# The end of FFN 0: order of the last output tile's sums, the next inputs and the residual rows, with two banks for selected columns

### What is the reference?

```python
x = x + attention_0(layernorm(x))
x = x + ffn_0(layernorm(x))          # silu(x w1^T) * (x w2^T), then @ w3^T; NF4 weights, hidden 1376
x = x + attention_1(layernorm(x))
x = x + ffn_1(layernorm(x))
```

### Which lines change?

On TensorE, only the first three units of tile 2 are summed before the last units of tiles 0 and 1. Tile 3 is summed in one piece between the inputs of tiles 0 and 1, where it was cut into three pieces ahead of the inputs of tiles 0, 1 and 2. The matmul for the residual rows is a function of its own; it stands ahead of the transpositions for tiles 0, 1 and 3 and behind them for tile 2. Selected columns go to bank 6 for even tiles and bank 4 for odd ones. VectorE and ScalarE follow the new order, and ScalarE splits the four weight units first.

```diff
 def selected(m):
-    return bank[6][:, 0:DT * OWN].rearrange("p (k n) -> p k n", k=DT)
+    return bank[(6, 4)[m % 2]][:, 0:DT * OWN].rearrange("p (k n) -> p k n", k=DT)
...
 # VectorE
-for m in range(QT):
-    weights1.low(dve, m)
+def next_residual(m):
     dve.wait_ge(s_y, m + 1)
     dve.scalar_tensor_tensor(out=x2[:, m, :], in0=DOWN[m][:, :], scalar=1.0 / (WS0 * HS), in1=xres[:, m, :],
                              op0=ALU.mult, op1=ALU.add).then_inc(s_x2, 1)
     dve.wait_ge(s_x2, m + 1)
     norm2.stats(dve, [m])
     norm2.apply(dve, m)
-    if m:
-        split_next(m - 1)
-split_next(QT - 1)
+
+weights1.low(dve, 0)
+weights1.low(dve, 1)
+next_residual(0)
+next_residual(1)
+weights1.low(dve, 2)
+next_residual(2)
+split_next(0)
+weights1.low(dve, 3)
+next_residual(3)
+for m in range(1, QT):
+    split_next(m)
...
 # TensorE
-down(2, range(0, LAST))
+down(2, range(0, 3))
+down(0, [LAST])
+down(1, [LAST])
+down(2, range(3, HT0))
+
+def residual_rows(m):
+    pe.wait_ge(s_x2, m + 1)
+    wait(pe, s_own, m // SHARE)
+    half = (m % SHARE) * OWN
+    pe.matmul(bank[7][half:half + OWN, :], select[:, :], x2[:, m, :], start=True, stop=True).then_inc(s_rows, 1)
 
 def next_input(m):
     wait(pe, norm2.s_lo, m - 1)
     norm2.transpose(pe, m, NEXT(m))
-    wait(pe, s_sello, m)
+    wait(pe, s_sello, m - 1)
     for k in range(DT):
         last = pe.matmul(selected(m)[:, k, :], xn[:, m, k * P:(k + 1) * P], select[:, :], start=True, stop=True)
     last.then_inc(s_sel, 1)
-    wait(pe, s_own, m // SHARE)
-    half = (m % SHARE) * OWN
-    pe.matmul(bank[7][half:half + OWN, :], select[:, :], x2[:, m, :], start=True, stop=True).then_inc(s_rows, 1)
-
-for m in range(QT - 1):
-    down(m, [LAST])
-for m, units in enumerate((range(0, 5), range(5, 10), range(10, HT0))):
-    down(QT - 1, units)
-    next_input(m)
-next_input(QT - 1)
+
+residual_rows(0)
+next_input(0)
+down(3, range(0, HT0))
+residual_rows(1)
+next_input(1)
+next_input(2)
+residual_rows(2)
+residual_rows(3)
+next_input(3)
...
 # ScalarE
-        if m % SHARE == SHARE - 1:
-            act.wait_ge(s_rows, m + 1)
-            act.activation(x2own[:, m // SHARE, :], bank[7][:, :], ACT.Copy).then_inc(s_own, 1)
-
-for m in range(QT):
-    weights1.high(act, m)
-    if m:
-        split_next(m - 1)
-split_next(QT - 1)
+
+def own_rows(t):
+    act.wait_ge(s_rows, SHARE * (t + 1))
+    act.activation(x2own[:, t, :], bank[7][:, :], ACT.Copy).then_inc(s_own, 1)
+
+for k in range(DT):
+    weights1.high(act, k)
+split_next(0)
+split_next(1)
+own_rows(0)
+split_next(2)
+own_rows(1)
+split_next(3)
 act.wait_ge(s_own, OT_)
```

### What did one profiled run look like?

The page is one execution under the profiler, slowest core; times in us unless marked ns, Lnnn a source line. Parts: engine busy times, 40 slices in busy tenths (PEclk is TensorE's granted clock), DMA queues, the critical chain, the costliest instruction groups (busy, mean ns, idle before and its releaser), DMA issues. The chain is left out here.

```text
span 571.1 us, 11255 instructions; the slowest of 8 cores (565.9 to 571.1 us)
## 1 busy us (share of the span) xinstructions
PE 449.4 (79%) x4604; PEld 224.4 (39%) x4604; DVE 411.9 (72%) x738; ACT 281.4 (49%) x361; POOL 123.8 (22%) x168
## 2 busy tenths in 40 slices
PE   3695778888189899999999999873637778769997
PEld 2352333323054344444444444433324444325544
DVE  6247988996787898888998843715886996357665
ACT  3332546645277787766967631314655557212110
POOL 3601323584200000000000000135098833000000
PEclk9997579979788999999999999958757677969999
DMA  8932000014001111011102011025443232000000
GB/s 244 272 77 77 20 2 3 2 6 78 1 2 38 38 41 31 9 38 39 39 2 51 9 56 29 28 82 146 157 157 130 88 111 76 2 0 1 1 19 18
DMA packets 29155, 31.70 MB, mean 56 GB/s; under 512 B 12848, under 2 KB 18608, under 8 KB 28848
## 3 DMA queue, kind: packets, MB, share of 16 engines
q1 hardware_dynamic: 28096, 30.30, 18.7%
q10 hardware_dynamic: 1008, 0.69, 0.5%
HBM read 26.63 MB, written 0.52 MB: 48 GB/s over the span
## 5 line engine op out<-in xcount | busy, mean ns | idle before, releaser
L1160 ACT ACTIVATE nf_sign<-nf_vn,nf_offset 128x1536 f16<-128x1536 f32 x70 | 107.3, 1572 | 2.1 <-PEq L509 2.0
L647 ACT ACTIVATE a_PT<-score 128x1024 f32<-128x1024 f32 (+2 forms) x80 | 64.7, 811 | 75.8 <-PE score L839 47.3
L673 DVE TENSOR_REDUCE a_Mx<-score 128x2 f32<-128x256 f32 (+2 forms) x96 | 79.6, 859 | 20.8 <-PE score L811 20.3
L1150 DVE TENSOR_SCALAR nf_over<-nf_vn 128x1536 f16<-128x1536 f32 x80 | 76.2, 952 | 0.0
L839 PE MATMUL score<-a_Qst,a_Kst 50*128 50x128 f16 (+5 forms) x256 | 34.5, 314 | 42.8 <-DMA a_Qst<-a_msp 18.5
L279 POOL TENSOR_TENSOR f_n_rstd<-f_n_ve,mhalf 128x1 f32<-128x1 f32 x8 | 5.1, 641 | 223.2 <-DVE f_n_ve L274 223.2
L1183 PE MATMUL score<-nf_over,nf_diag 64*64 64x512 f16 x320 | 31.9, 389 | 24.5 <-DVE nf_dq L1287 11.4
L1183 PE MATMUL score<-nf_sign,nf_diag 64*64 64x512 f16 x480 | 45.0, 388 | 0.0
L825 PE MATMUL score<-a_Kst,a_Qst 48*128 48x128 f16 (+2 forms) x192 | 34.1, 362 | 13.2 <-DMA a_Qst<-a_qs 8.7
L855 PE MATMUL turn<-a_PT,a_V 128*32 128x128 f32 (+5 forms) x512 | 41.8, 441 | 1.2 <-DVE a_msp L683 1.1
L560 POOL TENSOR_SCALAR_AFFINE_SELECT a_PT<-a_PT 128x256 f32<-128x256 f32 x64 | 29.8, 482 | 52.1 <-ACT a_PT L647 51.5
(11 more groups left out here) (229 smaller groups left out, 1067.7 us busy)
## 6 DMA issues: line engine op xcount, KB each, us to landing
nf_raw<-in_w SPq DMA_DIRECT2D x22, 256.0 KB, 3.9
dq_unit<-in_w SPq DMA_DIRECT2D x5, 1024.0 KB, 7.6
nf_w<-in_w SPq DMA_DIRECT2D x1, 2816.0 KB, 17.6
w_raw<-in_wqkv SPq DMA_DIRECT2D x4, 512.0 KB, 8.8
xres<-in_w SPq DMA_DIRECT2D x2, 1024.0 KB, 5.2
ao<-in_w SPq DMA_DIRECT2D x2, 1024.0 KB, 7.2
nf_vn<-in_wqkv SPq DMA_DIRECT2D x4, 384.0 KB, 4.1
a_Qst<-a_qs SPq DMA_DIRECT2D x21, 64.0 KB, 2.5
```

Source lines behind the costliest of these rows:

```text
L647: act.activation(PT[hh][:, :, chunk_at[c]:chunk_at[c] + chunk_n[c]], score[pair_of["T", s, hh, c]][:, :, 0:chunk_n[c]], ACT.Exp, scale=sca ...
L673: dve.tensor_reduce(Mx[:, u, :, e, qt], score[pair_of["S", g, hh, t]][:, :, s_at[qt]:s_at[qt] + KEYS * (qt + 1)], AX.X, ALU.max).then_inc( ...
L1150: dve.tensor_scalar(over[place % len(over)], unit.vn[i % 2][:, :], NF4_BOUNDS[k], first, ALU.is_le if k < ZERO else ALU.is_gt, ALU.mult).t ...
L1160: act.activation(signs[made % len(signs)], unit.vn[i % 2][:, :], ACT.Sign, scale=SIGN_LINES[n][0], bias=self.offset[:, n:n + 1]).then_inc( ...
```

### What were the times without the change?

| what | value |
|---|---|
| profiled execution, its own time | 574.12 us |
| span of the profile, slowest core (core 1) | 571.1 us |
| spans of the 8 cores | 565.9 to 571.1 us |
| TensorE busy over the span | 449.4 us (79%) |
| VectorE busy over the span | 411.9 us (72%) |
| granted clock, 342 to 366 us | 1.00 |
| granted clock, 366 to 372 us | 0.98 |
| granted clock, 372 to 377 and 377 to 384 us | 0.50 and 0.50 |
| granted clock, 384 to 390 us | 0.88 |
| TensorE busy, 360 to 366 us | 6.00 us |
| TensorE busy, 366 to 372 us | 3.59 us |

### What was predicted before the run?

TensorE bounds until tile 3's sums end, then the last tile's chain. From 366.62 us, two inputs of 2.4 us and evictions of 1.1 us end at 372.6 against 376.83, 4.2 us sooner: 570.8 us, range 568.6 to 572.8.

### Did it help?

Run time went down by 1.1%.

| | before | changed |
|---|---|---|
| device time, median of 10 runs each | 573.89 us (572.14 to 577.12) | 567.89 us (565.65 to 568.36) |
| profiled execution | 574.12 us | 567.20 us |
| spans of the 8 cores | 565.9 to 571.1 us | 558.9 to 565.5 us |
| start of the last `f_hT_lo` to the first matmul of attention 1 | 33.1 us on all cores | 27.8 us on all cores |
| from there to the first eviction of attention 1 | 5.0 to 5.3 us | 4.3 to 4.4 us |

The ratio is 0.9886, with a 95% interval of 0.9867 to 0.9906: 1.1% faster, which is 6.5 us on 573.89 (5.4 to 7.6); the medians lie 6.0 us apart and the means 6.5. The fourth row of the table is the measure for what follows. The last `f_hT_lo` comes before anything that the change moves, so the cores' different starts drop out of it.

A forecast was written before the change was run, and what follows sets the result against it.

The forecast's parts named there:

- the direction: Whole kernel: faster by over 0.2%, chance 0.92; within 0.2%, chance 0.05; slower, chance 0.03.
- the work left for TensorE: After tile 3's sums: two inputs remain from 366.62 us, 2.4 us each, without a gap at full clock, to 371.5 us.
- The tail behind TensorE: End of the block: last high and low evictions of selected columns add an estimated 1.1 us, to 372.6 us.
- the start of attention 1: Attention 1 still begins at half clock after an unchanged 3.65 us gap; the clock's rise can move a microsecond either way.
- The gain passed the barrier whole: Before attention 1: it starts behind a barrier with all its loads, so the 4.2 us gain should reach the end whole.
- The clock inside the block: Behind tile 3's sums: TensorE at full clock; before, the same row matmuls took 1.97 us instead of 1.07.
- the way to the slow side: Attention 1 and later gaps: some 10 us more at half speed, costing 5 us, ending near 576 us; slower: chance 0.03.

### Why the direction was right and the size too small

**The main cause.** The change removes an idle time of TensorE ahead of the last token tile's input, 2.41 us in the trace before, and with it a fall of TensorE's clock to 1.2 GHz. In the changed kernel the end of FFN 0, from the start of the last low fp16 part of the hidden units to the first matmul of attention 1, takes 27.8 us on every core, where it took 33.1. TensorE works without a gap and at 2.4 GHz to the end of the block. That is 5.3 us of the 6.5 us (5.4 to 7.6) that the whole kernel gained. Attention 1 then runs its query and key projections in 27.3 us on average over the cores, where it took 28.9, with less time at the lower clock; that is 1.6 us more. Together they make 6.9 us, within the interval.

**Idle time and clock are two prices, and runs part them.** With the idle time of the old order filled with 11 spare matmuls, the end of the block took 31.3 us in place of 33.1: the clock alone costs 1.8 us there. More lies at the start of attention 1: its first eviction came 4.2 to 4.5 us after its first matmul in place of 5.0 to 5.3, and its query and key projections took 27.1 to 27.6 us on six cores in place of 28.6 to 29.3. That is 1.5 us, nearly all of what the change gains there. The other 3.5 us of the 5.3 are, to within the readings, the idle time itself (the filler occupied 2.5 us) and 1.0 us of row matmuls that now run side by side.

**What keeps the gap closed is several parts together.** VectorE needs 3.0 us for the last tile, from its sum to the normalised tile. Before, it also began 1.5 us late, behind a weight split that waited for ScalarE; with this split behind the last tile in the old order, TensorE's idle time ahead of the last input fell from 2.41 to 0.94 us. The forecast had this wait nowhere: it put the whole idle time down to too little work behind the last sums, and by luck the change moves the split too. In the new order VectorE is there first. With the last tile's sums cut into three again, 1.44 us of idle time came back, about 0.5 of them for an eviction that VectorE now makes behind the last tile, and the end of the block took 29.3 us, or 30.4 on the three cores where the clock fell. With the last units of tiles 0 and 1 late again it took 28.7 us. These amounts don't add up to 5.3, since each part fills a gap that another one may fill too. The second selection bank was not tried alone. The two runs with the old single bank show selections of the last tile that wait for the eviction ahead of them, for 0.21 us (idle time filled) and 1.08 us (split moved).

**The step that failed: the work left for TensorE.** The forecast said that two tiles' inputs remain behind the end of the old sums, 2.4 us each, so that TensorE ends 24.8 us after the last low part starts. It ended after 23.9. The first of the two inputs started when it should, 20.0 us after the last low part (19.9 forecast), but both took 3.9 us and not 4.9. A tile's input was taken as transpositions, selection and row matmuls, one behind the other. But the changed kernel puts the row matmuls of tiles 2 and 3 next to each other, and they write different halves of a bank's partitions. The trace has two matmuls for each tile's rows; all four were through in 1.0 us, where the two of one tile take 1.0 us alone. With the two pairs apart, TensorE came to its last selection 1.1 us later, and the end of the block took 29.3 us (0.4 us of that because ScalarE then evicts the rows ahead of the last transposed tile). The Trainium skill, TensorE: Matmul & The Clock Gate, "Part 3: Packing small matmuls — row/col tiling", says that matmuls with few output columns can run concurrently in the array when each writes PSUM partitions of its own column group. By that rule the two tiles' rows would pass at once, and the trace agrees (their matmuls start 0.007 us apart, 1.01 us for all); that it takes the different halves no run here tries apart from the order. I had the diff and the 64-column shape before me and priced the rows as a queue. The tail behind TensorE, put at 1.1 us, measured 0.9, so the end of the block gained 5.3 us where 4.2 were forecast.

**A second term of the wrong size: the start of attention 1.** I had the half clock there unchanged, with a microsecond either way in the range. It is shorter: the clock fell about when attention 1 started and was at 2.4 GHz again by 382 us in the trace, 3.4 us after its first matmul, where before it had stayed at 1.2 GHz for some 5.5 us of it. That gave 0.8 us to the first eviction on average over the cores, and 1.6 us to the last matmul of the query and key projections. It is not the same in every order that ends the block without a long idle time: with the row matmuls apart, attention 1 again needed 5.2 to 5.3 us to its first eviction on every core, and in the kernel with the late last units three cores took 4.3 us and five 5.3. The Trainium skill, on the same page in "Part 1: The HAM clock gate", says that the gate's window runs freely and that the moment at which the clock rises depends on where the first matmul falls in it. The split among cores that run the same instructions agrees with that: with the late last units the clock rose 3.0 to 3.1 us after the first matmul on those three cores, and 5.6 to 5.9 us after it on the five.

**The level.** The forecast subtracted its gain from 575.04 us, a median of three runs; ten runs of the same kernel give 573.89. This 1.1 us is measurement and no mechanism. With 1.1 us from the end of the block and 1.6 from attention 1 it makes 3.8 us, and 570.8 less 3.8 is 567.0, where 567.89 was measured. The 0.9 us between are less than the ten runs of a kernel scatter, and no run assigns them.

**What held.** The gain passed the barrier whole: last eviction to first matmul of attention 1 takes 3.0 us before (376.83 to 379.84) and 3.1 after (375.49 to 378.57). The clock inside the block stayed full, as forecast, and nothing showed of the way to the slow side, a clock that stays low for longer later on: over the query and key projections of attention 1 the mean granted clock was 0.82 (core 5 of the changed kernel), and 0.73 before (core 1). The range was too narrow, since it gave the clock a microsecond and the count of TensorE's work nothing.

### What carries over to other kernels?

Where an engine waits for the last tile of a stage, price the gap twice, as idle time and as the clock that falls behind it: here 2.4 us of idle time cost 1.8 us more in the same block and about 1.5 us in the next. Order the work so that some that is ready stands behind the last tile's sums, as long as the other engine's chain for this tile (3.0 us), and keep split and eviction work off the engine that starts this chain. But look at what such work frees: moved behind the last tile, a split held back an eviction for which TensorE waited 1.08 us, and an eviction that stood there itself cost about 0.5. When you count matmuls that are to fill or to end a stretch, look at their columns and output partitions first: two neighbours with 64 columns each, to different halves of the partitions, took the time of one here.

### What did the hardware show that was not expected?

- Row matmuls of 128x64 by 512 in float32: 1.0 us for the two of one tile, and 1.01 us for the four of two neighbouring tiles that write different halves of a bank; the second tile's start 0.007 us after the first's.
- The length of an idle time alone did not tell whether the clock falls. After 2.41 us it fell on all eight cores, after 1.44 us on three of eight, and after two idle times of 0.94 and 1.08 us with 0.6 us of transpositions between them on two of eight. The kernel with the filled gap started attention 1 at full clock after 3.65 us of idle time on four of eight cores (its first matmul took 0.38 us, not 0.59), and the clock fell within the next half microsecond; on the other four it had fallen up to 0.5 us before. The moment at which the idle time comes counts as well.
